# A four-layer graph network kernel: third layer kept turned and worked in wide pieces

### What is the reference?

```python
x = layernorm(x + sage(x))        # two mean-aggregate convolutions
# GIN: sum over the edges, two products, each with a batch norm over the nodes
aggr = segment_sum(x[src], dst)
h = (1 + eps) * x + aggr
h = relu(batchnorm(h @ W1.T + b1, g1, beta1))
h = relu(batchnorm(h @ W2.T + b2, g2, beta2))
x = layernorm(x + h)
# edge layer: maximum over the edges
msg = concat([x[dst], x[src] - x[dst]]) @ W.T + b
x = layernorm(x + segment_max(msg, dst))
x = layernorm(x + gat(x))         # attention over the edges
```

### Which lines change?

The first GIN product moves between the steps of the GIN walk: TensorE turns the block of the sum and of the node features, and what it makes is kept turned (features on the partitions). The second product goes in 25 pieces of 512 nodes. The relu, the residual and the squares are made on the turned tile; its blocks are then the stationary operand of the edge product, whose weights have their mean over the features taken out, with one more column for the node's mean and a one-column product of the squares, so that the norm is a scale of the result. The own half and the normed node features are made in the edge layer, one block for every two chunks (`own_block`, `x2_block`); the turned-back maxima then have one pair of banks of PSUM instead of two. Setup of weights and the final waits are cut from the diff below.

```diff
+LAST_THIRD = 3 * ((CHUNKS - 1) // 3) + 1
+WRITTEN_FROM = {SAGE1: 1, SAGE2: LAST_THIRD, GIN: LAST_THIRD}
+WIDE = 4 * P
+WIDES = -(-NODES // WIDE)
...
         lot_c = hot[:, 2, 0:LOT * D].rearrange("p (b f) -> p b f", f=D)
-        stats = hot[:, 2, 0:GROUPS * 6].rearrange("p (g t) -> p g t", t=6)
+        hin = work[:, 0, 0:2 * P].rearrange("p (a n) -> p a n", a=2)
+        stats = (work[:, 1, 0:BLOCKS * 6].rearrange("p (g t) -> p g t", t=6),
+                 hot[:, 1, 0:WIDES * 6].rearrange("p (g t) -> p g t", t=6))
+        h_wide, squares = (work[:, a, :].rearrange("p (a n) -> p a n", a=2) for a in range(2))
+        z_wide = hot[:, 0, :].rearrange("p (a n) -> p a n", a=2)
+        z_ps = ps[:, 0:4, :].rearrange("p (a c) (i f) -> p a (c i) f", a=2, i=2)
+        OWN_AT, X_AT, BACK_BANK = 7, 6, 4
...
-            sp.wait_ge(used["edge"], 1)
+            sp.wait_ge(S["hot_free"], 1)
...
             gathers(GIN)
-            pool.wait_ge(stored["edge"], 16 * GROUPS)
+            for a in range(2):
+                pool.wait_ge(z_stored[a], 16 * len(range(a, WIDES, 2)))
...
+            def gin1_steps(k):
+                b = k - CHUNKS
+                if 0 <= b < BLOCKS:
+                    pe.wait_ge(S["acc_done"], k + WALKS_BEFORE[GIN] * (STEPS + 1) + 1)
+                    o = bank(TURN_BANK, b % 2)
+                    turn(o[:, P:2 * P], X[:, b, :])
+                    turn(o[:, 0:P], acc[:, b, 0:D]).then_inc(turned["gin1"], 1)
+                if 1 <= b <= BLOCKS:
+                    at = (b - 1) % 2
+                    pe.wait_ge(fed["gin1"], b)
+                    if b >= 3:
+                        pe.wait_ge(used["gin1"], b - 2)
+                    mm(bank(MIX_BANK, at)[:, 0:P], wts["g1"][:, :], hin[:, at, :]).then_inc(mixed["gin1"], 1)
+
+            def gin2_wide(g):
+                at = wide_cols(g)
+                n = at.stop - at.start
+                pe.wait_ge(copied["gin2"], g + 1)
+                if g >= 2:
+                    pe.wait_ge(used["gin2"], g - 1)
+                mm(bank(MIX_BANK, g % 2)[:, 0:n], wts["g2"][:, :], h_wide[:, g % 2, 0:n]).then_inc(mixed["gin2"], 1)
+
+            def z_rows_wide(g):
+
+                pe.wait_ge(S["squared"], g + 1)
+                if g >= 2:
+                    pe.wait_ge(used["edge"], g - 1)
+                at = wide_blocks(g)
+                for i, b in enumerate(range(at.start, at.stop)):
+                    mm(z_ps[:, g % 2, i, 0:D + 1], Y[:, b * P:(b + 1) * P], w_edge[:, D:2 * D + 1])
+                    last = mm(z_ps[:, g % 2, i, SQUARE_COL:SQUARE_COL + 1], squares[:, g % 2, i * P:(i + 1) * P],
+                              w_edge[:, 2 * D:2 * D + 1])
                 last.then_inc(mixed["edge"], 1)
+
+            def own_block(b):
+
+                if b:
+                    pe.wait_ge(S["x2_out"], b)
+                    pe.wait_ge(S["own_out"], b)
+                at = Y[:, b * P:(b + 1) * P]
+                turn(ps[:, X_AT, 0:P], at)
+                mm(ps[:, OWN_AT, 0:D], at, w_edge[:, 0:D]).then_inc(S["own_mixed"], 1)
...
+                if k == CONSTS_STEP + 1:
+                    pe.wait_ge(S["w_own"], 1)
+                    mm(ps[:, MIX_BANK + 1, 0:2 * D], ones[:, :], w_edge[:, 0:2 * D]).then_inc(S["w_mean"], 1)
...
-            walk(GIN)
-            dense("gin1", turn_nodes("gin1"), mix_gin("gin1", wts["g1"]))
...
+            walk(GIN, gin1_steps)
+            for g in range(WIDES):
+                gin2_wide(g)
+            for g in range(WIDES):
+                z_rows_wide(g)
...
-            def back_turn(c, r, first=False):
+            def back_turn(c, r):
                 pe.wait_ge(S["scanned"], c + 1)
-                if not first:
-                    pe.wait_ge(S["back_copied"], c - 1)
+                if c:
+                    pe.wait_ge(S["back_copied"], c)
                 for j in range(J):
-                    last = turn(ps[:, 4 + 2 * (r % 2) + j // 4, (j % 4) * P:(j % 4 + 1) * P],
+                    last = turn(ps[:, BACK_BANK + j // 4, (j % 4) * P:(j % 4 + 1) * P],
...
-            pe.wait_ge(used["edge"], GROUPS + 1)
+            pe.wait_ge(used["edge"], WIDES)
             rows_turn(0, 0)
...
+            for c in range(1, CHUNKS):
+                rows_turn(c, c % RING)
+                back_turn(c - 1, (c - 1) % RING)
+                if c % 2:
+                    own_block(c // 2)
             back_turn(CHUNKS - 1, RING - 1)
...
-            grouped(act, copy_turned("gin1", G))
+            for b in range(BLOCKS + 1):
+                if b < BLOCKS:
+                    act.wait_ge(turned["gin1"], b + 1)
+                    nc.scalar.copy(Yn[:, b, :], ps[:, TURN_BANK + b % 2, P:2 * P]).then_inc(copied["gin1"], 1)
+                if b >= 1:
+                    act.wait_ge(mixed["gin1"], b)
+                    nc.scalar.activation(acc_flat[:, (b - 1) * P:b * P], ps[:, MIX_BANK + (b - 1) % 2, 0:P],
+                                         ACT.Identity, bias=vecs[:, 0:1]).then_inc(used["gin1"], 1)
...
+            def normed_relu(n, layer, g):
+                at = wide_cols(g)
+                nc.scalar.activation(h_wide[:, g % 2, 0:at.stop - at.start], acc_flat[:, at], ACT.Relu,
+                                     bias=bn[:, layer, 3:4], scale=bn[:, layer, 2:3]).then_inc(copied[n], 1)
...
             act.wait_ge(S["gin_ready"], 1)
-            grouped(act, normed_relu("gin2", 0))
+            normed_relu("gin2", 0, 0)
+            normed_relu("gin2", 0, 1)
+            for g in range(WIDES):
+                at = wide_cols(g)
+                act.wait_ge(mixed["gin2"], g + 1)
+                nc.scalar.activation(acc_flat[:, at], ps[:, MIX_BANK + g % 2, 0:at.stop - at.start], ACT.Identity,
+                                     bias=vecs[:, 3:4]).then_inc(used["gin2"], 1)
+                if g + 2 < WIDES:
+                    normed_relu("gin2", 0, g + 2)
             root()
+
+            def z_root(g):
+                at = wide_blocks(g)
+                act.wait_ge(S["var_ready"], BLOCKS + g + 1)
+                nc.scalar.activation(rstd[:, at], rstd[:, at], ACT.Sqrt).then_inc(S["root_ready"], 1)
+
+            def z_store(g):
+                at = wide_blocks(g)
+                n = at.stop - at.start
+                act.wait_ge(used["edge"], g + 1)
+                act.dma_start(z_rows.rearrange("(b p) f -> p b f", p=P)[:, at, :],
+                              z_wide[:, g % 2, 0:n * D].rearrange("p (b f) -> p b f", f=D)).then_inc(z_stored[g % 2], 16)
+
             act.wait_ge(S["gin_ready"], 2)
-            grouped(act, normed_relu("gin3", 1))
...
+            normed_relu("edge", 1, 0)
+            normed_relu("edge", 1, 1)
+            for g in range(WIDES + 2):
+                if g < WIDES:
+                    at = wide_cols(g)
+                    act.wait_ge(fed["edge"], g + 1)
+                    nc.scalar.activation(squares[:, g % 2, 0:at.stop - at.start], Y[:, at], ACT.Square
+                                         ).then_inc(S["squared"], 1)
+                if g + 2 < WIDES:
+                    normed_relu("edge", 1, g + 2)
+                if 1 <= g <= WIDES:
+                    z_root(g - 1)
+                if g >= 2:
+                    z_store(g - 2)
 
...
+            def x2_block(b):
+
+                act.wait_ge(S["own_mixed"], b + 1)
+                settle(act)
+                nc.scalar.activation(X[:, ds(b, 1), :].rearrange("p o f -> p (o f)"), ps[:, X_AT, 0:D], ACT.Identity,
+                                     bias=mv[:, ds(b, 1), 1:2].rearrange("p o t -> p (o t)"),
+                                     scale=rstd[:, ds(b, 1)]).then_inc(S["x2_out"], 1)
+
+            def back_lap(lap):
                 for r in range(RING):
                     back_copy(lap * RING + r, r)
+                    if r % 2 == 0:
+                        x2_block(lap * (RING // 2) + r // 2)
+
+            act.wait_ge(S["z_stats_out"], 1)
+            back_lap(0)
+            with act.Fori(1, LAPS) as lap:
+                back_lap(lap)
             root()
...
+                    up(v.scalar_tensor_tensor(out=w_edge[:, 0:2 * D], in0=ps[:, MIX_BANK + 1, 0:2 * D], scalar=-1.0 / D,
+                                              in1=w_edge[:, 0:2 * D], op0=ALU.mult, op1=ALU.add))
                 b = k - CHUNKS
                 if 0 <= b < BLOCKS:
...
+            def gin1_in(b):
+                dve.wait_ge(copied["gin1"], b + 1)
+                if b >= 2:
+                    dve.wait_ge(mixed["gin1"], b - 1)
+                v.scalar_tensor_tensor(out=hin[:, b % 2, :], in0=Yn[:, b, :], scalar=eps1[:, :],
+                                       in1=ps[:, TURN_BANK + b % 2, 0:P], op0=ALU.mult, op1=ALU.add
+                                       ).then_inc(fed["gin1"], 1)
+
+            def gin1_stats(b):
+                dve.wait_ge(used["gin1"], b + 1)
+                up(v.bn_stats(stats[0][:, b, :], acc_flat[:, b * P:min((b + 1) * P, N_NODES)]))
+
```

(153 more changed lines are left out.)

7 lines of the change are left out of this document (2 added, 5 removed).

### What did one profiled run look like?

The page is one execution under the profiler, slowest core; times in us unless marked ns, Lnnn a source line. Parts: engine busy times, 40 slices in busy tenths (PEclk is TensorE's granted clock), DMA queues, the critical chain, the costliest instruction groups (busy, mean ns, idle before and its releaser), DMA issues. The chain is left out here.

```text
span 10820.5 us, 120790 instructions
## 1 busy us (share of the span) xinstructions
PE 5100.9 (47%) x25191; PEld 4614.1 (43%) x25192; DVE 4171.3 (39%) x6588; ACT 1595.7 (15%) x4397; POOL 7577.2 (70%) x7979
## 2 busy tenths in 40 slices
PE   4455466544446654444444483333333144444442
PEld 4444455444445554444444153333333134444442
DVE  4555422222223432222222532222222566666667
ACT  0111111000001100000000210111111034444443
POOL 7777777777777777777776007777777557777776
PEclk7676777666666766666667655555555576666666
DMA  4222222222222222222221004555555242222222
GB/s 93 54 54 53 58 63 64 54 53 53 53 53 61 64 57 53 53 53 53 53 53 46 0 25 125 132 132 132 132 132 131 70 83 54 54 54 54 54 54 51
DMA packets 814923, 735.17 MB, mean 68 GB/s; under 512 B 384564, under 2 KB 661868, under 8 KB 814348
## 3 DMA queue, kind: packets, MB, share of 16 engines
q0 software_dynamic: 254016, 522.34, 20.0%
q1 hardware_dynamic: 492194, 167.73, 6.7%
q10 hardware_dynamic: 68560, 43.12, 1.3%
HBM read 595.55 MB, written 137.01 MB: 68 GB/s over the span
## 5 line engine op out<-in xcount | busy, mean ns | idle before, releaser
L544 PE MATMUL ps<-ring,onehot 128*128 x18880 | 3681.5, 377 | 3875.8 <-SPq L318 2783.4
L544 PEld LDWEIGHTS ps<-ring,onehot 128*128 128x128 f32 x18880 | 3472.6, 286 | 4072.0 <-issue 4072.0
L454 POOL DMA_INDIRECT ring<-z_rows,idx_ring x1568 | 1479.4, 944 | 1054.7 <-DMA z_rows<-acc 576.4
L454 POOL DMA_INDIRECT ring<-wh_rows,idx_ring x1568 | 1481.2, 945 | 595.0 <-issue 474.8
L454 POOL DMA_INDIRECT ring<-x_rows,idx_ring x1568 | 1479.4, 943 | 495.5 <-issue 477.5
L454 POOL DMA_INDIRECT ring<-h_rows,idx_ring x1568 | 1479.5, 944 | 493.3 <-issue 477.5
L454 POOL DMA_INDIRECT ring<-in_x,idx_ring x1568 | 1484.8, 947 | 479.0 <-issue 475.8
L1034 DVE SCALAR_TENSOR_TENSOR onehot<-key,first_node,ps 128x1024 f32<-128x1024 f32 x1180 | 1509.1, 1279 | 763.1 <-issue 736.9
L1046 DVE TENSOR_TENSOR acc<-acc,ps 128x129 f32 x1180 | 338.2, 287 | 3252.3 <-PE ps L544 3249.5
L1413 DVE TENSOR_TENSOR_SCAN work<-onehot,work,ps 128x1024 f32<-128x1024 bf16 x195 | 457.7, 2347 | 1493.0 <-PE ps L547 1493.0
L547 PE MATMUL ps<-ident,ring 128*128 128x128 f32 x1568 | 385.9, 428 | 1258.9 <-SPq L318 1258.9
(11 more groups left out here) (165 smaller groups left out, 3061.5 us busy)
## 6 DMA issues: line engine op xcount, KB each, us to landing
max_rows<-ring SPq DMA_DIRECT2D x392, 256.0 KB, 4.0
onehot<-starts_dram SPq DMA_DIRECT2D x196, 256.0 KB, 3.7
ring<-in_x,idx_ring POOLq DMA_INDIRECT x1568
ring<-h_rows,idx_ring POOLq DMA_INDIRECT x1568
ring<-x_rows,idx_ring POOLq DMA_INDIRECT x1568
ring<-z_rows,idx_ring POOLq DMA_INDIRECT x1568
ring<-wh_rows,idx_ring POOLq DMA_INDIRECT x1568
idx_ring<-in_src SPq DMA_DIRECT2D x784, 4.0 KB
```

The source lines that it names most:

```text
L454: pool.indirect_dma_start(ring[:, r * J + j, 0:cols], None, table[q], bass.IndirectOffsetOnAxis(idx_ring[:, r, j:j + 1], 0)).then_inc(gath ...
L544: return nc.tensor.matmul(o, lhsT, rhs, start=start, stop=stop)
```

### What were the times without the change?

| what | before |
|---|---|
| median of three runs | 10824.85 us |
| profiled execution, own time / span | 10822.63 us / 10820.5 us |
| busy: PE, DVE, ACT, POOL | 5100.9, 4171.3, 1595.7, 7577.2 us |
| busy share of POOL | 70% |
| mean granted TensorE clock | 0.657 |
| granted clock, 5900 to 6000 us, then 6000 to 6500 us | 0.92, then 0.50 to 0.53 |
| granted clock, 7500 to 8000 us (edge layer) | 0.58 |

### Did it help?

New time over old: 0.9638, so faster.

The kernel takes 10433.29 us (median of four runs, 10431.76 to 10435.81) where it took 10825.09 us: a ratio of 0.9638, 95% interval 0.9622 to 0.9655. That is 391.8 us less. The forecast was 10,464 us.

The account below looks back on a forecast made before the run. Gathers were taken to bound nearly all but the dense GIN stage, whose 576.4 us wait would become 215 (about 18, 53, 120 and 24), 361 less. That gave 10,464 us, range 10,410 to 10,540.

Parts of the forecast that it names:

- a walk bound by the gathers would hide it: GIN walk: the first product goes into a walk that the gathers bound, emptying most of the 576.4 us wait.
- the walk's tail: End of the GIN walk, now carrying the first product: about 18 us, after a wait of 17.9 us in the walk before.
- the gathers bound all else: Outside the dense GIN stage: the gathers bound nearly all the rest, in the edge layer 321 in 400 us.
- the edge layer would keep its pace of 10 us a chunk: Edge layer: TensorE's 6.9 us of 10, plus about 0.9 us for every two chunks, leaves the gathers' pace unchanged.
- the rival: Edge layer: ring-freeing stores delayed 2 us a chunk, 196 times, take back 392 us, near 10,856 us; chance 0.03 slower.
- The edge product, forecast at 120 us: Dense GIN stage: 25 pieces of four blocks, 3.1 us of product plus 1.7 us not overlapped, 4.8 us each.
- The two scales, the filling and the last store: Dense GIN stage: two batch-norm scales, the filling and the last store add about 24 us.
- the 215 us forecast: GpSimd's wait for the last z_rows: the dense stage's terms sum to 215 us in place of 576.4, 361 less.
- The second product was forecast at 53 us: Dense GIN stage: 25 pieces paced by ScalarE, two passes over 512 columns at about 2.1 us a piece.

### Why was the prediction right?

The main cause of the measured 391.8 us is that GpSimd waits 183.1 us instead of 576.4 us for the edge layer's rows: the dense part of the GIN stage, which alone kept the gathers waiting, went from four passes to two. Three pieces make it up.

The first product left the path. It took 81.9 us there before the change. With it taken out of the walk again, the wait grew by 75.2 us and the kernel by 71.0. The prediction said that a walk bound by the gathers would hide it, and it does: the walk's tail is 12.2 us, where 18 were forecast.

The second product went from 132.7 to 37.1 us. The overlap of its pieces, with the clock that came with it, did most: with one piece of 512 at a time the stage took 93.7 us, TensorE's clock was 0.50 throughout, and the kernel took 53.1 us more. Of these 56.6 us of the stage an estimate of 24 is the slower product (2.08 us in place of 1.12 in each of 25 pieces). Width did less: with pieces of 256, two under way, it took 48.1 us and the kernel 6.6 us more. The shares depend on the order: with one piece under way the step from 256 to 512 columns, together with the bias moved from VectorE to ScalarE, is worth up to 39.0 us.

The last two passes, 349.9 us, became one of 129.7 us, at a granted clock of 0.50 before and 0.51 after. This is the largest piece. The traces show it whole, but no run splits it. Three things changed at once: two passes became one of wide pieces; the layer norm became a scale of the edge product (the fold); and the own half left the stage, with the bias product that stood beside each of its products. The last matters at that clock, because TensorE paced the last pass before: it was busy for 221.35 of 240.1 us, the bias products alone for 77.6 us, and the own half with its bias took an estimate of 135 us (2.76 us for two blocks, 49 times). After the change TensorE was busy for 87.4 us in the stage.

Three runs tell something of it, all at a clock of 1.00 after their first 7 to 12 us of products. With the norm made apart, in the same single pass of wide pieces, the stage took 95.4 us; with the own half put back, but without the bias products, 95.1 us. With the fold kept, the own half left in the edge layer and spare turns that nobody reads added for TensorE, it took 93.6 us. So at that clock the fold and the own half's move show some 2 us each, as far as one can compare stages that began at 0.50 for unequal times and did unequal work. At 0.50, where the change was made and measured, neither was put back. What all these runs share is one pass of 25 pieces, more than one under way, and no bias product. Two passes of wide pieces were not run, nor the bias products put back, nor both put-backs at once, so the parts of the 220.2 us are argued and not shown.

Point by point. That the gathers bound all else: right; all of the gain is in one wait. That the edge layer would keep its pace of 10 us a chunk with the own half and a single pair of banks: right, 321 gathers in 400 us before and after; the rival, 2 us a chunk more, did not come. The room there was larger than reckoned: 16 turns of 0.428 us were taken as 6.9 us of TensorE a chunk, but 0.428 us is the mean of records that overlap, and TensorE was busy for 145.1 of 400 us before and 155.7 after, 3.6 and 3.9 us a chunk. The edge product, forecast at 120 us as 3.1 us of TensorE and 1.7 us of waiting a piece: 127.2 us up to its last store, with 3.56 and 1.55 in a piece of 5.11. The 3.1 us came near in part by luck: its product of 0.478 us is the mean of one record, and a float32 product leaves two that overlap; a block took 0.86 us where 0.78 was reckoned. The two scales, the filling and the last store, forecast at 24 us, were 4.0 and 2.1 for the scales and 2.5 for the last store to land, 8.6 us; the filling is in the times of the products.

So two terms were mis-sized, 15.4 us in the scales, filling and last store and 18 us in the second product, which with 5.8 us in the walk's tail and 7.2 us the other way in the edge product make the 32 us between the 215 us forecast and the 183 measured. The second product was forecast at 53 us and measured at 35.0 from its first relu to its last statistics. The prediction took a relu of 256 columns, 0.600 us, and made two passes over 512 into 2.1 us a piece. The trace shows 0.801 us for the relu of 512 and 0.682 for the bias, which overlap a little: 1.31 us a piece. From 256 to 512 columns the relu grew by only 0.20 us, so about 0.40 us of it is fixed (0.600 less 0.20 for the first 256). The Trainium skill, page "ScalarE: Activation LUTs", section "What ACT_TABLE_LOAD costs", has the line for it: 186 ns and 0.833 ns a column, 93 ns for each per-partition operand, and an overlap of about 93 ns back to back. By it a relu with such a scale and bias over 512 columns is an estimate of 0.80 us, and the trace agrees with 0.801.

One thing the prediction did not ask was the clock. It took its product from rows at a clock of 0.50, and the edge product ran there again, so its sum held. That was luck: the spare turns, which add work only, went with a clock of 1.00 and took 40.8 us off, to 10392.52 us, below the forecast's range of 10,410 to 10,540. The Trainium skill, page "TensorE: Matmul & The Clock Gate", Part 1, says that the clock has a half and a full level, set by how busy the engine has been; the two levels agree with the 0.50 and 1.00 of these rows. That the busy time of a profile foretells the level, no run here shows: the last pass before the change was busy for 221.35 of 240.1 us and stayed at 0.50.

### What carries over to other kernels?

When a dense stage alone holds back the next stage's gathers, count its passes and what is under way in each: hiding one pass in the walk (77.9 us), keeping two wide pieces in flight (95.6 us) and merging two passes, with the own half and its bias products out of the way (220.2 us), gave all of the 393 us. What the algebra of the fold gave is shown only at the higher clock, where it was about 2 us. Read what paces a pass before crediting its shape: small products, such as the bias of one partition here, can hold TensorE for 77.6 us. Size a ScalarE pass by its fixed part and its slope, not by doubling a narrow one. Read the granted clock of each stage before and after; where it is 0.50 and TensorE pauses in every piece, work put into the pauses can cost less than nothing, as it did here, in one run.

### What was not expected of the hardware?

More work made the stage shorter. With eight spare turns a piece, a piece of the edge product took 3.47 us at a clock of 1.00, against 5.11 us at 0.50 without them. TensorE had worked almost without a gap (7.98 of 8 us) before and while the clock rose. With the norm made apart it rose too, after 8 us in which TensorE was busy for only 3.64, and within the 4 us that followed, in which it was busy for 3.88.

The busy share in the trace did not tell the clock: the kernel before was 92% busy (221.35 of 240.1 us) through its last pass at 0.50, while the kernel with the norm apart held 1.00 with 11.92 of 20 us busy. Why is open.
